# Triangle layers with product units of 32 channels, a transposed tile in place of a product with the identity, and a norm's scale moved into the convolution

**Profile.** The page is one execution under the profiler, slowest core; times in us unless marked ns, Lnnn a source line. Parts: engine busy times, 40 slices in busy tenths (PEclk is TensorE's granted clock), DMA queues, the critical chain, the costliest instruction groups (busy, mean ns, idle before and its releaser), DMA issues. The chain is left out here.

```text
span 4862.7 us, 211919 instructions
## 1 busy us (share of the span) xinstructions
PE 4500.4 (93%) x88240; PEld 3844.9 (79%) x88240; DVE 3415.4 (70%) x5606; ACT 2494.3 (51%) x6334; POOL 2182.3 (45%) x1193
## 2 busy tenths in 40 slices
PE   8899978999958999999699999998899978999966
PEld 7788867888847888888678888887788867788856
DVE  3799954899945666666556666663699953899966
ACT  4577744677624434334343443443577744677733
POOL 0799941999931000000300000000699950999920
PEclk9999989999979999999899999999999989999978
DMA  3000021000021000000300000002000012000012
GB/s 91 19 25 26 25 59 50 23 25 26 24 79 57 13 16 16 13 16 13 98 27 13 16 16 13 16 11 84 25 25 25 25 49 61 23 25 25 25 60 86
DMA packets 189073, 165.80 MB, mean 34 GB/s; under 512 B 26576, under 2 KB 183760, under 8 KB 188880
## 3 DMA queue, kind: packets, MB, share of 16 engines
q1 hardware_dynamic: 188880, 163.09, 11.1%
HBM read 112.69 MB, written 50.33 MB: 34 GB/s over the span
## 5 line engine op out<-in xcount | busy, mean ns | idle before, releaser
L830 POOL TENSOR_TENSOR tri_work<-tri_v,tri_work 128x1024 f32<-128x1024 f32 x768 | 1803.1, 2376 | 69.9 <-PE tri_psum L573 67.5
L749 DVE TENSOR_TENSOR tri_work<-tri_v,tri_psum 128x1024 f32<-128x1024 f32 x1280 | 1505.4, 1217 | 182.1 <-PE tri_psum L573 168.4
L573 PE MATMUL tri_psum<-tri_work 128*32 128x64 f32 x65536 | 1114.6, 222 | 44.5 <-issue 23.9
L573 PEld LDWEIGHTS tri_psum<-tri_work 128*32 128x32 f32 x65536 | 971.4, 110 | 205.1 <-issue 76.0
L1320 ACT ACTIVATE global_work<-global_psum,global_work 128x512 f32<-128x512 f32 x512 | 351.6, 687 | 936.8 <-PE global_psum L1270 936.8
L1289 PE MATMUL global_psum<-global_v_parts,global_pT_high 128*128 128x512 f32 x2048 | 774.1, 413 | 7.7 <-DVE global_pT_low L1381 4.1
L1363 DVE TENSOR_REDUCE global_work<-global_work 128x1 f32<-128x512 f32 x512 | 349.5, 683 | 446.2 <-ACT global_work L1320 446.2
L1402 POOL TENSOR_TENSOR global_work<-global_work,global_bp 128x256 f32<-128x256 f32 x64 | 47.1, 736 | 1327.9 <-DVE global_work L1357 1327.9
L1292 PE MATMUL global_psum<-global_v_parts,global_pT_low 128*128 128x256 f32 x2048 | 574.6, 281 | 0.0
L1289 PEld LDWEIGHTS global_psum<-global_v_parts,global_pT_high 128*128 128x128 f32 x2048 | 385.6, 188 | 102.8 <-DVE global_pT_low L1381 23.3
L1270 PE MATMUL global_psum<-global_k_high,global_q_high 128*128 128x512 f32 x1024 | 422.0, 412 | 12.5 <-DVE global_q_low L1340 12.0
(11 more groups left out here) (155 smaller groups left out, 7116.5 us busy)
## 6 DMA issues: line engine op xcount, KB each, us to landing
tri_work<-in_x SPq DMA_DIRECT2D x192, 128.0 KB, 2.0
tri_work<-x SPq DMA_DIRECT2D x192, 128.0 KB, 2.0
x<-tri_work SPq DMA_DIRECT2D x128, 128.0 KB, 1.7
tri_work<-in_x SPq DMA_DIRECT2D x128, 64.0 KB, 2.2
global_work<-x SPq DMA_DIRECT2D x16, 512.0 KB, 4.5
xn<-global_work SPq DMA_DIRECT2D x16, 512.0 KB, 5.0
qT<-global_work SPq DMA_DIRECT2D x32, 256.0 KB, 2.2
global_work<-qT SPq DMA_DIRECT2D x64, 128.0 KB, 2.2
```

The lines of the kernel that those rows point to most:

```text
L573: mm = nc.tensor.matmul(psum[32 * g:32 * g + 32, OW, to:to + N], v1_diag[:, at_diag:at_diag + 32], src[:, at_ * N:at_ * N + N], start=(u = ...
L749: nc.vector.tensor_tensor(prod_d[k % 2].rearrange("p (d j) -> p d j", d=CU), v2[:, c:c + CU, :], psum[:, A[n.slot], head * N:(head + 1) * ...
L830: nc.gpsimd.tensor_tensor(prod_p[k % 2].rearrange("p (d j) -> p d j", d=CU), v2[:, c:c + CU, :], a_sb[n.slot][:, h * N:(h + 1) * N].unsque ...
```

**Timings so far.**

| what | value |
|---|---|
| median of 3 runs | 4855.36 us |
| the profiled execution's own time | 4864.34 us |
| its span | 4862.7 us |
| PE busy | 4500.4 us (93%) |
| DVE busy | 3415.4 us (70%) |
| ACT busy | 2494.3 us (51%) |
| POOL busy | 2182.3 us (45%) |
| products on POOL (line 830) | 768, mean 2376 ns |
| products on DVE (line 749) | 1280, mean 1217 ns |
| unit matmuls (line 573) | 65536 records, 1114.6 us busy |

**Reference program.**

```python
def triangle(x_in, Wq, Wk, Wv1, Wv2, Wo, ...):          # H = 8 heads, d_k = 32
    q, k, v1, v2 = ((x_in @ W).reshape(B, N, N, H, d_k) for W in (Wq, Wk, Wv1, Wv2))
    scores = einsum('bilhd,bljhd->biljh', q, k) / sqrt(d_k)
    att = softmax(scores, axis=2)
    out = einsum('biljh,bilhd,bljhd->bijhd', att, v1, v2)
    h = _layer_norm(x_in + out.reshape(B, N, N, E) @ Wo, ln_agg_g, ln_agg_b)
    mlp = relu(h @ W1 + b1) @ W2 + b2
    return _layer_norm(mlp + h, ln_out_g, ln_out_b)

def conv(x, kernel):                                     # the centre tap is masked out
    return depthwise_3x3(x, kernel) + x
```

**Patch.**

- A unit has 32 channels, a whole head: 8 units in a pair (5 on VectorE, 3 on GpSimd) in the order DDPDDPDP, where there were 16 in the order DDDPDPDPDPDDPDPD. The product buffers double in size; which one a unit uses now depends on whether the pair is odd or even, so TensorE's loop holds two pairs, as those of the other engines do.
- TensorE: the last norm's input gets the tile hT by two transposes ahead of the w2 matmuls, in place of two float32 matmuls with the identity behind them.
- ScalarE computes Exp(-0.5 * Ln(var + eps)) in place of Sqrt, from one table set loaded ahead of the loop; VectorE's reciprocal is dropped, and the refinement after it stays.
- In the second triangle layer the scale and bias of the last norm (two GpSimd operations) are left out of the layer; the convolution applies them per channel as it copies the transposed rows into its image.

```diff
-CU = 16
+CU = 32
...
-    UNITS = "DDDPDPDPDPDDPDPD"
+    UNITS = "DDPDDPDP"
     NU = len(UNITS)
...
-    D_CHANNELS = [(0, CU * k) for k in range(6)] + [(1, CU * k) for k in range(4)]
-    P_CHANNELS = [(0, 3 * D + CU * k) for k in range(2)] + [(1, 2 * D + CU * k) for k in range(4)]
+    D_CHANNELS = [(0, CU * k) for k in range(3)] + [(1, CU * k) for k in range(2)]
+    P_CHANNELS = [(0, 3 * D)] + [(1, 2 * D + CU * k) for k in range(2)]
     CHANNELS = {"D": D_CHANNELS, "P": P_CHANNELS}
...
                     pe.wait_ge(s["d_ready"], after(n, ND, k + 1))
-                    src = prod_d[k % 2]
+                    src = prod_d[(ND * n.slot + k) % 2]
                 else:
...
                     pe.wait_ge(s["p_ready"], after(n, NPL, k + 1))
-                    src = prod_p[k % 2]
+                    src = prod_p[(NPL * n.slot + k) % 2]
                 if u == 0:
...
                     unit(n, 0)
-                    unit(n, 1)
                 if dense:
...
                 if units:
-                    for u in range(2, 6):
+                    for u in range(1, 3):
                         unit(n, u)
...
                     pe.wait_ge(s["on_ready"], after(old - 1))
+                    for k in range(KC):
+                        nc.tensor.matmul(psum[:, X, k * P:k * P + P], hT[:, k * P:k * P + P], eye, is_transpose=True,
+                                         start=(k == 0), stop=False, skip_group_check=True)
                     for f in range(FC):
-                        nc.tensor.matmul(psum[:, X, 0:E], reluT[:, f * P:f * P + P], w2[:, f, :],
-                                         start=(f == 0), stop=False, skip_group_check=True)
-                    for k in range(KC):
-                        mm = nc.tensor.matmul(psum[:, X, k * P:k * P + P], hT[:, k * P:k * P + P], eye,
-                                              start=False, stop=(k == KC - 1), skip_group_check=True)
+                        mm = nc.tensor.matmul(psum[:, X, 0:E], reluT[:, f * P:f * P + P], w2[:, f, :],
+                                              start=False, stop=(f == FC - 1), skip_group_check=True)
                     mm.then_inc(s["w2_mm"], 1)
                 if units:
-                    for u in range(6, 9):
+                    for u in range(3, 5):
                         unit(n, u)
...
                     mm.then_inc(s["pairT_mm"], 1)
-                if units:
-                    unit(n, 9)
-                    unit(n, 10)
-                if prep:
                     pe.wait_ge(s["probs_ready"], after(nxt))
...
                 if units:
-                    unit(n, 11)
+                    unit(n, 5)
                 if prep:
...
                 if units:
-                    for u in range(12, 16):
+                    for u in range(6, 8):
                         unit(n, u)
...
                         act.wait_ge(s["mean2"], after(old))
-                    nc.scalar.activation(root, var_of, ACT.Sqrt, bias=eps).then_inc(s["root"], 1)
+                    nc.scalar.activation(log, var_of, ACT.Ln, bias=eps).then_inc(s["log"], 1)
+                    act.wait_ge(s["log"], after_root(n, 1, 1))
+                    nc.scalar.activation(near, log, ACT.Exp, scale=-0.5).then_inc(s["root"], 1)
                 if prep:
...
                 if dense:
-                    act.wait_ge(s["rstd"], after_root(n, 5))
+                    act.wait_ge(s["rstd"], after_root(n, 4))
                     act.wait_ge(s["hT_mm"], after(prv - 1))
...
+            nc.scalar.preload_act_table_set("natural_log_exp_and_others")
             pair_steps(act, body)
...
                 if units:
-                    unit(n, 4)
-                    unit(n, 5)
+                    unit(n, 2)
                 if prep:
...
                 if units:
-                    unit(n, 6)
-                    unit(n, 7)
+                    unit(n, 3)
                 if dense or last:
...
                     dve.wait_ge(s["root"], after_root(n, 1, 1))
-                    nc.vector.reciprocal(near, root).then_inc(s["rstd"], 1)
+                    nc.vector.scalar_tensor_tensor(tmp1, var_of, EPS_TRI, near, ALU.add, ALU.mult).then_inc(s["rstd"], 1)
                     dve.wait_ge(s["rstd"], after_root(n, 1))
-                    nc.vector.scalar_tensor_tensor(tmp1, var_of, EPS_TRI, near, ALU.add, ALU.mult).then_inc(s["rstd"], 1)
+                    nc.vector.scalar_tensor_tensor(tmp2, tmp1, -0.5, near, ALU.mult, ALU.mult).then_inc(s["rstd"], 1)
                     dve.wait_ge(s["rstd"], after_root(n, 2))
-                    nc.vector.scalar_tensor_tensor(tmp2, tmp1, -0.5, near, ALU.mult, ALU.mult).then_inc(s["rstd"], 1)
-                    dve.wait_ge(s["rstd"], after_root(n, 3))
                     dve.wait_ge(s["hn_ready"], after(prv - 1))
...
                     nc.vector.scalar_tensor_tensor(rstd, tmp2, 1.5, near, ALU.add, ALU.mult).then_inc(s["rstd"], 1)
-                    dve.wait_ge(s["rstd"], after_root(n, 4))
+                    dve.wait_ge(s["rstd"], after_root(n, 3))
                     nc.vector.scalar_tensor_tensor(shift, mean_of, -1.0, rstd, ALU.mult, ALU.mult).then_inc(s["rstd"], 1)
                 if units:
-                    unit(n, 8)
-                    unit(n, 9)
+                    unit(n, 4)
...
                 if units:
-                    for u in range(0, 6):
+                    for u in range(0, 3):
                         unit(n, u)
-                if last:
+                if last and scaled:
                     pool.wait_ge(s["on_ready"], after(old))
...
             sp.dma_start(tap[:, k, :], taps.rearrange("a b (k p) -> k p (a b)", p=P)[k], allow_slow_non_contiguous=True).then_inc(s["taps_in"], 16)
-        sp.wait_ge(s["taps_in"], 16 * KC + CREDIT)
+        for dst, src in ((norm_g, weight), (norm_b, bias)):
+            sp.dma_start(dst[:, :], src.rearrange("(k p) -> p k", p=P), allow_slow_non_contiguous=True).then_inc(s["taps_in"], 16)
+        sp.wait_ge(s["taps_in"], 16 * (KC + 2) + CREDIT)
...
                         nc.scalar.activation(img[:, k, bass.ds((i + 2) * 8 + 1, 8), 1:N + 1],
-                                             psum[:, 2 * nxt.slot + k, :].rearrange("p (r c) -> p r c", c=N), ACT.Copy
+                                             psum[:, 2 * nxt.slot + k, :].rearrange("p (r c) -> p r c", c=N), ACT.Identity,
+                                             bias=norm_b[:, k:k + 1], scale=norm_g[:, k:k + 1]
                                              ).then_inc(s["image_copy"], 1)
```

More of the change, by code:

```diff
@@ L156, in high_part, with triangle_layer @@
     return lib.tensor_copy(to, of)
-def triangle_layer(nc, consts, x, w, out, name):
+def triangle_layer(nc, consts, x, w, out, name, scaled):
     with ExitStack() as ctx:
@@ L181, in triangle_layer @@
         neg_max_i = neg_max.rearrange("p (r i) -> p r i", r=R)
-        work = sb("work", [P, 15744])
+        work = sb("work", [P, 19840])
         at = [0]
@@ L188, in part @@
             at[0] += n
-            assert at[0] <= 15744
+            assert at[0] <= 19840
             return work[:, at[0] - n:at[0]]
@@ L212, in triangle_layer @@
         stats1, stats2 = small[:, 48:54], small[:, 54:60]
-        root, near, rstd, shift = (small[:, 60 + 2 * k:62 + 2 * k] for k in range(4))
+        log, near, rstd, shift = (small[:, 60 + 2 * k:62 + 2 * k] for k in range(4))
         eps = small[:, 70:71]
@@ L229, in triangle_layer @@
                  "o_copy", "wo_mm", "h0_ready", "stats1", "mean1", "stats2",
-                 "mean2", "root", "rstd", "hn_ready", "hT_mm", "hT_copy", "w1_mm",
+                 "mean2", "log", "root", "rstd", "hn_ready", "hT_mm", "hT_copy", "w1_mm",
                  "relu_ready", "w2_mm", "on_ready", "scaled", "out_ready", "out_stored",
@@ L484, in pair_steps, with after_root @@
                     straight(n)
[L486 to L501, removed]
+            def after_root(n, nth=4, per=4):
                 return (n.number + b - 1) * per + nth + CREDIT
@@ L529, in store @@
                     def store(m, i):
-                        sp.wait_ge(s["out_ready"], after(m))
+                        sp.wait_ge(s["out_ready"] if scaled else s["on_ready"], after(m))
                         sp.dma_start(out_toks[bass.ds(b, 1), bass.ds(i, 1)].rearrange("a s p c -> p (a s c)"),
@@ L657, in _ @@
                     mm.then_inc(b1_mm, 1)
-                    single_steps(pe, body)
+                    pair_steps(pe, body)
                 @block.scalar
@@ L748, in unit @@
                         dve.wait_ge(s["unit_mm"], product_free(n, k, "D"))
-                        nc.vector.tensor_tensor(prod_d[k % 2].rearrange("p (d j) -> p d j", d=CU), v2[:, c:c + CU, :],
+                        nc.vector.tensor_tensor(prod_d[(ND * n.slot + k) % 2].rearrange("p (d j) -> p d j", d=CU), v2[:, c:c + CU, :],
```

(13 more changed lines are left out.)

**Forecast.** TensorE was taken as the bound, at 15.56 us a pair; less 0.4 us saved, plus 2.05 us waiting for VectorE, gave 17.2 us, over 128 pairs 211 us more: 5065 us, likeliest 5060 us, range 4960 to 5130 us.

**Effect.** Slower: a run takes 13.4% more time than it did.

The changed kernel takes 5503.48 us (median of 4 runs, 5497.63 to 5509.15) where the kernel before takes 4854.06 us: a ratio of 1.1342, 95% interval 1.1328 to 1.1355, 649 us slower. The profiled execution took 5509.15 us, its span is 5507.4 us.

A forecast was written before the change was run, and what follows sets the result against it.

The forecast's parts named there:

- the sum: Per pair in the triangle layers' pair loops: 15.56 - 0.4 + 2.05 = 17.2 us, times 128 pairs 211 us more: 5065 us.
- The wait for VectorE: TensorE, each pair behind w2: product there after about 3.05 us, one unit of about 1.0 us meanwhile, about 2.05 us waiting.
- The savings: TensorE, each pair: about 0.2 us from transposes and 0.2 us from fewer, longer units, 0.4 us together.
- the transposes: TensorE, turning the tile back: two passes of 0.36 us replace four of 0.54 us, about 0.2 us saved a pair.
- the longer units: TensorE, each pair: fewer, longer units save seams, with 0.17 us of weight-load idle before a group; 0.2 us allowed.

**Why the prediction was wrong.**

**The step that failed: the sum had no term for TensorE's loop.** The change also makes TensorE's loop hold two pairs in place of one, since five and three units in a pair need a buffer that depends on whether the pair is odd or even. The prediction of 5060 us passed over this part of the diff. It is the main cause of the measured outcome: with TensorE's loop put back to one pair and the rest of the change kept, the kernel took 5064.49 us in place of 5503.48 us, 439 of the 649 us; with nothing but the loop of two pairs put into the kernel before, it took 5404.78 us in place of 4851.52 us. The first of these two runs also had to change which product buffer a unit uses; the second changed nothing else. The mechanism: a turn of two pairs is 2216 matmul and weight-load records, where the one pair of the kernel before was 1112. The engine does not keep a program of that length and fetches it again each time that it jumps back to the start, 13 times in each of the four loops. The instruction queue moved 713 packets in place of 137, 9.44 MB more, 16.4 KB a packet; between 300 and 600 us, in the middle of one loop, it moved 74 packets, 11 for each turn of 44.4 us, where the kernel before moved none. At one such return TensorE stood still for 3.38 us and 1.83 us, and then ran some microseconds with its clock granted at 0.50, so that a product of 1.13 us took 2.08 us. In all that is 439 / 56 = 7.8 us a turn. That the length counts, and not the two pairs, is shown by kernels that kept the loop of two pairs and left channels out of TensorE's contraction: with 1704 records in a turn the queue moved 598 packets and the kernel took 5282 us, with 1448 it moved 118 packets, none of them between 300 and 600 us, and took 4973 us.

The Trainium skill has such a rule in "Runtime: NRT & Kernel Launch", section "Instruction fetch mechanics": instructions come in blocks of 16 KiB, and a taken branch whose target lies outside the current window of two pages stalls the engine until that page is fetched. The packets of 16.4 KB and the standstill right behind the turn agree with it, the window of two pages does not: loops of up to 1448 records, several such pages long, were not fetched again. The same section puts what TensorE holds at 2048 instructions; by that the turn of 1704 records and its few dozen other instructions would have stayed, and it did not. The measurement decides: what counted here lay between 1448 and 1704 records.

**The wait for VectorE: right, in mechanism and size.** The prediction said that VectorE's fourth product is begun only behind bn_stats2 (the statistics of the last norm), which waits for the w2 matmuls, and that TensorE, with one unit of 1.0 us to do meanwhile, waits about 2.05 us in every pair. The trace after has 266.7 us of such waits, 2.08 us a pair, and single ones of 2.04 us. With the order of the units changed alone, so that GpSimd's units stand between, the wait fell to 0.3 us a pair and the kernel took 5283.29 us, 220 us less. With the loop back to one pair and this wait left in, a pair took 17.42 us where 17.2 us was forecast, and the kernel 5064 us where 5060 us was forecast. That the total comes so close is in part luck: 17.42 us in place of 15.56 us in all 128 pairs would be 238 us, and 213 us were measured.

**The savings: right in their sum, and small.** 0.4 us a pair was allowed, half for the transposes and half for the longer units. With the loop of one pair and the order changed, TensorE's work in a pair fell from 15.56 to 15.20 us. From start to start the two transposes took 0.27 us where the four passes took 0.54 us, so the transposes gave 0.27 us of this, and about 0.09 us is left for the longer units.

**What is left.** With the loop of one pair and the order changed, the kernel took 4898.83 us, 1.0096 times the kernel before. What is left is 0.94 us a pair of waits for products, against 0.36 us a pair saved. The longer units cost by what they make wait; that they cost in themselves no run shows. The other parts of the change (Exp and Ln in place of Sqrt, the scale and bias moved into the convolution) were not tried alone; in the pair of 16.14 us of that kernel ScalarE was busy for 8.88 us and GpSimd for 15.01 us, and TensorE waited for neither.

**The range.** It was set around one mechanism, 4960 to 5130 us, and reached no case in which a part of the diff that had not been priced costs something.

**What to carry to other kernels.**

When a diff changes how many steps a loop of TensorE holds, count the matmul and weight-load records of a turn, before and after, and look at the page's line for the instruction queue: a loop that is fetched again shows as packets that grow with the number of turns, as "issue" idle time right behind the turn, and as a low granted clock after it. When units get larger, walk the in-order engine's program again from each cross-engine wait, and put between that wait and the unit that needs its product as much of other work on the consumer as the larger product takes; here one change of order in a string was worth 220 us with the long loop and 166 us with the short one.

**What the runs showed of the hardware that was not expected.**

- TensorE's loop of 1448 records runs from what the engine holds; one of 1704 is fetched again at each return to its start, whole and a little more. From 300 to 600 us the queue moved 74, 74 and 67 packets with 2216, 2088 and 1704 records in a turn of 44.4, 40.9 and 41.0 us: 11, 10 and 9 packets a turn. One packet holds about 256 records: 16 in place of 12 channels left out takes 128 records from each pair in TensorE's program; in each of two batches of two layers six pairs are fetched, four outside the loop and two in it, so 3072 records fewer in all, and the packets fell from 118 to 106. By that estimate the three loops are 8.7, 8.2 and 6.7 packets long.
- A standstill costs more than its own time. Behind 3.38 and 1.83 us the clock was granted at 0.50 for 3 us and more. Waits of 2.04 us in every pair of 17.42 us left the mean granted clock at 0.99; in the kernel with 12 channels left out, with waits of about 3 us in every pair of 17.1 us and less work between them, it was 0.90, and a group of 40 records behind a wait took 1.30 us in place of 0.77 us.
- The same refill cost 553 us in the kernel before, whose TensorE hardly waits for another engine, and 439 us in the changed kernel, whose TensorE does. Of the 553 us, 387 us are more idle time before the unit matmuls (431.3 against 44.5 us), and 157 us are more busy time for the same work (4657.1 against 4500.4 us).
